# Expert items and attention pieces placed by a table of slots

## The edit

- The items of an experts step are placed by a table `AT`, and those of steps 8 to 11 by another, `TAIL`. On GpSimd they were in a plain order and are in slots now.
- The attention layer is cut into nine pieces a pair ("pre", "scale", "turn", "raw", "norm", "yx", "kq", "max", "exp" and "main", where "yx" is GpSimd's alone). The table `ATTN` gives each a slot, counted from the first slot of step 8 of the experts layer before; slots under 128 lie in its steps 8 to 11, those from 128 on behind it. Some of its tiles and PSUM banks are others.
- The scores of each pass are issued one slot at a time, each waiting for the exponential (or maximum) of two slots before; the matmuls of the two passes alternate.
- The high bf16 part of q and k is written by ScalarE from PSUM, where VectorE copied it from the f32 tile.
- The routing arithmetic has 5 VectorE instructions in place of 9 behind the reduction.

```diff
@@ -46,9 +46,59 @@
 WROW = B2_AT + P
-def first_slot(b):
-
-    return 15 + 2 * b
+AT = {"x_stats": 0, "x_moments": 0, "max1": 3, "div2": 6, "div3": 7, "z": 12, "z_stats": 13, "z_moments": 13, "q_mid":
+      11, "k_mid": 15, "acc": 14, "acc_stats": 17, "acc_moments": 17, "max0": 17, "take0": 24, "div0": 21, "div1": 24,
+      "x_add": 29, "take1": 30, "key": (21, 24, 25, 27, 28), "place": (30, 31, 31, 33), "m1T": 0, "turn2": 6, "turn3":
+      8, "x_turn": 7, "q": 9, "anT": 9, "k": 11, "wo": 12, "v": 13, "xd0": 14, "xd1": 14, "up": (15, 17, 19, 21, 23,
+      25, 27), "down": (18, 20, 21, 24, 27, 28, 30), "m0T": 17, "turn0": 19, "turn1": 24, "ranks": 30, "y": (4, 5),
+      "yt": 7, "qev": 9, "kev": 12, "anc": 9, "vev": 12, "zn": (17, 18), "en": (21, 22), "xt0": 13, "xt1": 14, "relu":
+      (15, 17, 19, 21, 23, 25, 27), "x_rstd": 0, "scatter": 2, "gather": 2, "v1": 4, "weights": 7, "rest1": (6, 14),
+      "z_rstd": 14, "rest2": (16, 17), "acc_rstd": 19, "xs": 20, "eg": 20, "yr": 28}
...
+TAIL = {"x_stats": 0, "x_moments": 0, "max1": 9, "div2": 6, "div3": 7, "z": 12, "z_stats": 13, "z_moments": 13, "q_mid":
+        13, "k_mid": 15, "acc": 11, "acc_stats": 16, "acc_moments": 19, "max0": 17, "take0": 24, "div0": 19, "div1": 24,
+        "x_add": 29, "take1": 30, "key": (21, 24, 25, 28, 28), "place": (30, 31, 31, 33), "m1T": 1, "turn2": 5, "turn3":
+        7, "x_turn": 7, "q": 6, "anT": 9, "k": 14, "wo": 12, "v": 13, "xd0": 14, "xd1": 15, "up": (15, 17, 19, 21, 23,
+        25, 27), "down": (18, 20, 21, 24, 27, 28, 30), "m0T": 18, "turn0": 21, "turn1": 24, "ranks": 30, "y": (4, 5),
+        "yt": 8, "qev": 9, "kev": 12, "anc": 9, "vev": 14, "zn": (17, 18), "en": (21, 22), "xt0": 13, "xt1": 15, "relu":
+        (15, 17, 19, 21, 23, 25, 27), "x_rstd": 4, "scatter": 0, "gather": 4, "v1": 4, "weights": 5, "rest1": (11, 14),
+        "z_rstd": 14, "rest2": (16, 17), "acc_rstd": 16, "xs": 20, "eg": 20, "yr": 29}
...
+ATTN = {
+    33: ((0, "pre"),),
+    39: ((0, "scale"), (0, "turn"), (0, "raw")),
+    44: ((1, "pre"),),
+    47: ((0, "norm"), (1, "scale"), (0, "yx"), (1, "turn"), (1, "raw"), (0, "kq")),
+    58: ((2, "pre"),),
+    61: ((2, "scale"), (1, "norm"), (1, "yx"), (0, "max"), (2, "turn"), (2, "raw"), (0, "exp"), (0, "main"), (3,
+        "pre")),
+    68: ((1, "kq"),),
+    70: ((3, "scale"),),
+    71: ((2, "yx"), (2, "norm"), (1, "max"), (3, "turn"), (1, "exp"), (3, "raw"), (1, "main"), (2, "kq")),
+    76: ((4, "pre"),),
+    78: ((4, "scale"),),
+    79: ((3, "norm"), (2, "max"), (4, "turn"), (2, "exp"), (4, "raw"), (2, "main")),
+    80: ((3, "yx"),),
+    87: ((5, "pre"),),
+    90: ((5, "scale"), (3, "kq")),
+    93: ((4, "norm"), (3, "max"), (4, "yx"), (5, "turn"), (3, "exp"), (5, "raw"), (3, "main"), (5, "yx")),
+    104: ((4, "kq"),),
+    106: ((6, "pre"),),
+    107: ((6, "scale"), (5, "norm"), (4, "max"), (6, "turn"), (4, "exp"), (6, "raw"), (4, "main"), (5, "kq")),
+    128: ((7, "pre"),),
+    130: ((7, "scale"), (6, "norm")),
+    131: ((6, "yx"), (5, "max"), (7, "turn"), (5, "exp"), (7, "raw"), (5, "main"), (6, "kq")),
+    132: ((7, "norm"), (6, "max"), (7, "yx"), (6, "exp"), (6, "main"), (7, "kq")),
+    133: ((7, "max"), (7, "exp"), (7, "main")),
+}
+EXPERTS_AT = 133
...
-        LEADS = {"linear": {(PAIRS, i): i - 2 for i in range(PAIRS - 1)},
-                 "experts": {(PAIRS + 2, 28): -2, (PAIRS + 3, 8): -1}}
+        LEADS = {(PAIRS, i): i - 2 for i in range(PAIRS - 1)}
...
+                def early_attn(n, i):
+                    for q, piece in ATTN.get((n - PAIRS) * SLOTS_H + i, ()):
+                        follower(q, q % 2, piece)
...
+                elif name == "attn":
+                    for at in sorted(ATTN):
+                        if at >= 4 * SLOTS_H:
+                            if at == EXPERTS_AT:
+                                start_next()
+                            for q, piece in ATTN[at]:
+                                step(q, q % 2, piece)
...
-                    if pre:
+                            if pre and i == slot["rest1"][h]:
+                                pool.wait_ge((A.qev, A.kev)[h], c + 2)
+                                pool.tensor_tensor(qkr[h][:, :], qk32[h][:, :], PQ[h][:, 0, :],
+                                                   ALU.subtract).then_inc(A.r1, 1)
...
+                        if pre and i == slot["qev"]:
                             act.wait_ge(A.q, c + 2)
                             if later(c * 2 + 2):
                                 act.wait_ge(A.r1, c * 2 + 2)
+                            if later(c * 192 + 192):
+                                act.wait_ge(A.scr, c * 192 + 192)
+                            act.activation(PQ[0][:, 0, :], ahead(n)[1][:, :], ACT.Identity, bias=wt("bq")[:, 0:1],
+                                           scale=float(D1) ** -0.5)
...
@@ -1440,31 +1519,32 @@
                     b, s, q = i // 16, i % 16, c * 32 + (i - 32)
                     if att:
-                        if later(q):
-                            pe.wait_ge(A.e, q)
+                        if later(q - 1):
+                            pe.wait_ge(A.e, q - 1)
                         if s == 0:
                             pe.wait_ge((A.ml0, A.ml1)[b], c * 32)
                             pe.wait_ge(A.vcopied, c)
-                        for kt in range(2):
-                            for a in range(2):
-                                r = slice(64 * a, 64 * a + KROWS)
-                                last = pe.matmul(bank[1 + a][:, kt * T:(kt + 1) * T],
-                                                 KS[1 - par][r, b, s // 2, kt * P:(kt + 1) * P],
-                                                 QS[1 - par][r, b, s // 2, :], start=True, stop=True)
-                        last.then_inc(A.s, 2)
                     if mx:
-                        qt, g = s // 8, s % 8 // 2 * 2
-                        if later(c * 32 + i):
-                            pe.wait_ge(A.red, c * 32 + i)
+                        if later(c * 32 + (i - 1)):
+                            pe.wait_ge(A.red, c * 32 + (i - 1))
                         if s == 0:
                             pe.wait_ge((A.qkl0, A.qkl1)[b], c * 64 + 64)
-                        for u in range(2):
-                            for a in range(2):
-                                r = slice(64 * a, 64 * a + SLOTS * D1)
-                                last = pe.matmul(bank[3 + a][:, u * T:(u + 1) * T],
-                                                 QS[par][r, b, g + u, qt * P:(qt + 1) * P],
-                                                 KS[par][r, b, g + u, :], start=True, stop=True)
-                        last.then_inc(A.mx, 2)
+                    for k in range(2):
+                        if att:
+                            r = slice(64 * (s % 2), 64 * (s % 2) + KROWS)
+                            last_s = pe.matmul(bank[1 + s % 2][:, k * T:(k + 1) * T],
+                                               KS[1 - par][r, b, s // 2, k * P:(k + 1) * P],
+                                               QS[1 - par][r, b, s // 2, :], start=True, stop=True)
+                        if mx:
+                            qt, g, a = s // 8, s % 8 // 2 * 2, 1 - s % 2
+                            r = slice(64 * a, 64 * a + SLOTS * D1)
+                            last_m = pe.matmul(bank[3 + s % 2][:, k * T:(k + 1) * T],
+                                               QS[par][r, b, g + k, qt * P:(qt + 1) * P],
+                                               KS[par][r, b, g + k, :], start=True, stop=True)
+                    if att:
+                        last_s.then_inc(A.s, 1)
+                    if mx:
+                        last_m.then_inc(A.mx, 1)
...
-                        if i % 2 == 0:
-                            scores(c, par, i, mx, att)
-                        if att and i == 1:
...
+                shared = {"turned": 0, "summed": 0}
+
+                def step(q, par, piece):
+                    if piece == "max":
+                        pe.wait_ge(V.kqc, q * 2 + 2)
+                        if q > 0:
+                            pe.wait_ge(V.pc, q * 2)
                         for t in range(TP):
-                            last = pe.matmul(bank[5 + t // 2][:, (t % 2) * T:(t % 2) * T + T],
...
+                    if piece == "turn":
+                        pe.wait_ge(F.norm, q + (TOLD + 1))
+                        if q == 0:
+                            pe.wait_ge(A.ocopied, 4 * PAIRS)
+                        if shared["summed"]:
+                            pe.wait_ge(x_of[xp], shared["summed"] + base[xp])
                         for t in range(TP):
-                            last = pe.transpose(bank[0][:, t * P:(t + 1) * P], YV[par][:, t, :], ident)
+                            last = pe.transpose(bank[5][:, t * P:(t + 1) * P], YV[par][:, t, :], ident)
                         last.then_inc(F.turned, 1)
```

(85 more changed lines are left out.)

415 lines of the change are left out of this document (223 added, 192 removed).

## The program it belongs to

```python
x = x + 0.5 * _L0_ffn_ref(_layernorm(x), ...)
x = x + _L0_attn_ref(_layernorm(x), ...)
x = x + 0.5 * _L0_ffn_ref(_layernorm(x), ...)
x = x + 0.5 * _L1_ffn_ref(_layernorm(x), ...)   # "experts", run 0
x = x + _L1_attn_ref(_layernorm(x), ...)        # "attn"
x = x + 0.5 * _L1_ffn_ref(_layernorm(x), ...)   # "experts", run 1
...
# _L1_ffn_ref: 16 heads of 8 channels, 4 experts of width 512
probs = jax.nn.softmax(scores, axis=-1)
attn = jnp.einsum('bhqk,bkhd->bqhd', probs, v).reshape(B, T, D_MODEL) @ Wo + bo
x = _layer_norm(src + attn, ln1_g, ln1_b)
keys = (x @ router_w + router_b)[..., 0]
expert_idx = jnp.remainder(jnp.floor(keys).astype(jnp.int32), N_EXPERTS)
for e in range(N_EXPERTS):
    h = jax.nn.relu(x @ W1[e] + b1[e])
    ff_out = ff_out + jnp.where((expert_idx == e)[..., None], h @ W2[e] + b2[e], 0.0)
return _layer_norm(x + ff_out, ln2_g, ln2_b)
...
# _L1_attn_ref: one head of 128 channels, k, q and v each projected and layer-normed
values, k, q = _proj_ln(x, Wv, ...), _proj_ln(x, Wk, ...), _proj_ln(x, Wq, ...)
attn = jax.nn.softmax(jnp.einsum('blc,bLc->blL', k, q), axis=-1)
return jnp.einsum('blL,bLc->blc', attn, values) + x
```

## Baseline

| what | value |
|---|---|
| median of 3 runs | 1754.19 us (1751.3 to 1757.44) |
| the profiled execution, time and span | 1755.1 us, 1753.1 us |
| PE busy | 1215.3 us (69%) |
| DVE busy | 963.5 us (55%) |
| ACT busy | 798.3 us (46%) |
| POOL busy | 689.4 us (39%) |
| chain that ended last, by engine | PE 43%, DVE 21%, issue 12%, ACT 10%, POOL 4%, DMA 3% |

### Profiler output for the unedited kernel

One profiled execution on the slowest core, in us unless ns is written; L12 is line 12 of the kernel. 1 busy time (PEld: TensorE's weight loads), 2 busy tenths in 40 slices (PEclk: granted clock), 3 DMA queues, 4 the chain that ended last, 5 costly groups with the idle time before them and its releaser, 6 DMA issues.

```text
span 1753.1 us, 30060 instructions
## 1 busy us (share of the span) xinstructions
PE 1215.3 (69%) x10624; PEld 794.4 (45%) x10624; DVE 963.5 (55%) x3088; ACT 798.3 (46%) x1817; POOL 689.4 (39%) x679
## 2 busy tenths in 40 slices
PE   4688888885356788778767537663667788777753
PEld 3466656554113255445546524441234455444543
DVE  5345556555256766667633267845666576665321
ACT  3444454433125566556654302231555566555522
POOL 4223333346111326443434357651124344534252
PEclk9878889886558798889887767766877889889866
DMA  7000000000222233333222200002223323331133
GB/s 223 1 2 1 2 1 1 2 1 2 72 74 74 83 128 123 95 110 119 76 69 74 80 11 1 0 16 97 85 65 125 114 91 118 123 112 55 39 95 101
DMA packets 116332, 116.62 MB, mean 67 GB/s; under 512 B 9288, under 2 KB 100040, under 8 KB 116040
## 3 DMA queue, kind: packets, MB, share of 16 engines
q1 hardware_dynamic: 105184, 77.99, 14.3%
q0 software_dynamic: 11008, 36.81, 6.4%
HBM read 73.01 MB, written 42.15 MB: 66 GB/s over the span
## 4 chain that ended last, share of the span: by engine, by line
PE 43%; DVE 21%; issue 12%; ACT 10%; POOL 4%; another core or an unknown queue 4%; DMA 3%; SPq 2%; ACTq 0%; DVEq 0%; POOLq 0%
DVE NM L1988 7%; PE bank L1435 6%; PE bank L1398 5%; PE bank L1412 4%; PE bank L1464 4%; PE bank L1451 3%; PE bank L1173 2%; ACT HB L1013 2%; PE bank L1231 2%; PE bank L1539 2%; ACT PBS L1037 1%; PE bank L1202 1%; DVE st L1887 1%; PE bank L1631 1%
## 5 line engine op out<-in xcount | busy, mean ns | idle before, releaser
L1988 DVE TENSOR_REDUCE NM<-bank 128x2 f32<-128x512 f32 x512 | 346.1, 686 | 299.3 <-PE bank L1464 248.4
L1037 ACT ACTIVATE PBS<-bank 128x512 f32<-128x512 f32 x512 | 287.5, 599 | 341.2 <-PE bank L1451 288.4
L682 POOL TENSOR_TENSOR rs<-ve,half 128x4 f32<-128x4 f32 x88 | 90.4, 1027 | 499.9 <-DVE ve L1896 359.3
L1464 PE MATMUL bank<-KS,QS 48*128 48x256 bf16 x1024 | 119.1, 318 | 130.9 <-DVE NM L1988 93.6
L1451 PE MATMUL bank<-QS,KS 50*128 50x256 bf16 x1024 | 113.1, 304 | 90.7 <-ACT PBS L1037 44.8
L1435 PE MATMUL bank<-PBS,V 128*32 128x256 f32 x2048 | 168.8, 456 | 2.4 <-ACT PBS L1037 2.4
L1464 PEld LDWEIGHTS bank<-KS,QS 48*128 48x128 bf16 x1024 | 43.9, 103 | 184.7 <-DVE NM L1988 140.4
L1451 PEld LDWEIGHTS bank<-QS,KS 50*128 50x128 bf16 x1024 | 30.6, 97 | 187.8 <-issue 111.0
L779 POOL DMA_INDIRECT scr_x<-XS,POS x64 | 63.8, 997 | 103.4 <-DVE POS L1955 84.5
L1398 PE MATMUL bank<-XT,W 128*128 128x128 f32 x512 | 82.9, 312 | 27.7 <-ACT HB L1013 26.9
L910 ACT ACTIVATE DB<-bank 128x512 f32<-128x512 f32 x64 | 38.5, 602 | 130.9 <-PE bank L1187 130.8
(11 more groups left out here) (304 smaller groups left out, 2749.1 us busy)
## 6 DMA issues: line engine op xcount, KB each, us to landing
QS<-scr_q SPq DMA_DIRECT2D x64, 192.0 KB
KS<-scr_k SPq DMA_DIRECT2D x64, 192.0 KB
XD<-scr_x SPq DMA_DIRECT2D x16, 448.0 KB
scr_q<-PQ SPq DMA_DIRECT2D x32, 192.0 KB, 2.2
scr_k<-PQ SPq DMA_DIRECT2D x32, 192.0 KB, 2.2
scr_q<-PQ SPq DMA_DIRECT2D x32, 128.0 KB, 2.1
scr_k<-PQ SPq DMA_DIRECT2D x32, 128.0 KB, 2.1
scr_y<-YB SPq DMA_DIRECT2D x16, 256.0 KB
```

The lines of the kernel that those rows point to most:

```text
L682: pool.tensor_tensor(rs_[:, :], ve_[:, :], half[:, 0:ve_.shape[1]], ALU.pow).then_inc(rstd_sem, 1)
L1037: act.activation(PB[i % PB_SLOTS][:, :, :], bank[1 + i % 2][:, :].rearrange("p (k t) -> p k t", k=2), ACT.Exp).then_inc(A.e, 1)
L1464: last = pe.matmul(bank[3 + a][:, u * T:(u + 1) * T], QS[par][r, b, g + u, qt * P:(qt + 1) * P], KS[par][r, b, g + u, :], start=True, stop ...
L1988: dve.tensor_reduce(NM[:, 2 * b + qt, h:h + 3:2], bank[3 + i % 2][:, :].rearrange("p (u t) -> p u t", u=2), AX_X, ALU.max, negate=True).th ...
```

## Expected

The prediction took order and waiting, not a full engine, to bound the kernel where the change acts: 1754 us less 62 for the attention and 55 for the scores gives 1637 us, with a range of 1580 to 1700.

## On the chip

Run time went down by 3.7%.

The kernel after takes 1686.92 us (median of 8 runs, 1682.12 to 1691.29) against 1751.61 us before (8 runs): a ratio of 0.963, with a 95% interval of 0.9611 to 0.9648. That is 64.7 us faster. The profiled execution has a span of 1680.7 us, 72.4 less than the one of before, so the traces show some 8 us more than the medians.

What follows compares the result with a forecast made beforehand.

Steps and rivals of the forecast that it cites:

- The term for the scores: Score passes: one-slot issue fills one bank while the other is read; 40% of TensorE's 138 us idle, 55 us gained.
- The term for the attention: Attention behind the first experts layer: five pairs move into its tail; 92 us saved, 30 added, net 62 us less.
- three paces of a pair: Attention left behind the tail: pair 7's latency with pieces of two others, estimated at 50 us.
- VectorE's new work there: Experts' tail: takes in five eighths of the attention's work, 60 us of VectorE, against 70 us idle.
- the allowance for a fixed order: Experts' tail: each engine's order is fixed and pieces' waits hold up the experts' items, so 30 us added.
- the forecast's tail of 143 us: First experts layer, pair 4's add to pair 7's: 113 us before, with 30 us added for the attention pieces.
- the forecast's rival: Attention pieces stall the tail beyond their saving, single-slot scores only move TensorE's waits: about 1775 us; chance of slower 0.04.
- Copies and routing: Copies moved to ScalarE and shorter routing: worth about nothing, as TensorE does not wait for them.

Runs made afterwards that it cites:

- run 0: Not a follow-up run: the first of the two experts layers within one execution of the kernel; its full steps up to pair 4's add took 224.5 us before, 207.7 after.

## Review

### Why the forecast of a faster kernel held, and why its sum did not

**The direction and the range were right; the forecast gain of 117 us was nearly twice the measured 64.7.** 1637 us had been forecast, with 1580 to 1700 as the range; 1686.92 was measured. The two terms of the sum, 62 us for the attention and 55 for the scores, measured about 15 and 11; that the total came as near as it did is luck, owed to a gain that was not in the sum.

**The main cause of the gain was not in the sum.** The forecast looked for it in the attention's overlap and in the one-slot scores, and left out, without a word, that the other items of an experts layer's full steps (0 to 7) change their slots. With the old slots put back for these steps the kernel took 1717.1 us, 30.2 more: the table of slots is the largest single part of the change's gain. With the old slots and scores issued two slots at a time together it took 1727.1 us, 40.2 more, so these two reorderings carry about 40 of the 64.7 us. In the full steps of the first experts layer TensorE idled 52.8 us before, 46.1 with the old slots put back, and 38.9 to 41.7 in four traces with the new ones. It isn't one group of items: the experts' and routing items alone in their old slots cost 8.7 us, the attention heads' items alone 7.1, and the whole table about twice their sum. Two small moves are in neither group, and no run separates them from what the groups do together.

**The term for the scores, 55 us, was mis-sized.** It was read from TensorE's idle time of 138 us ahead of the scores. Scores issued one slot at a time gained 10.6 us when put alone into the kernel before, and the kernel after lost 11.2 us when they were issued two slots at a time again. The mechanism is there: the whole idle time ahead of scores fell by 32 us with this alone (221.6 to 149.7 + 39.8 = 189.5). But idle time of an engine is not time of the kernel. In the full steps of the first experts layer in that run TensorE idled 6.7 us less and was busy 6.9 us longer at a lower granted clock (0.83 for 0.86), and the stretch took 224.7 us for 224.5. That trace gains 9.0 and 3.0 us in the stretches up to the first pair's add of the two experts layers, and 2.9 us in the second layer's full steps.

**The term for the attention, 62 us, measured 15.2.** Five of the eight attention pairs were to be finished in the experts' tail, between the experts' adds of pair 4 and pair 7. What lies behind this tail fell by 83.0 us, to 58.6; the forecast had 50, three paces of a pair of "about 17 us", where its own division gives 17.8. The failing step is the tail: it was to grow by 30 us and grew by 67.8, from 112.7 to 180.4. Two sizes in it were off. VectorE's new work there was counted as 60 us, five eighths of what was seen behind the tail. But part of the attention stood in the tail before (VectorE was busy 42.9 us there, 22.6 in the same tail of the second experts layer), and pieces of pairs 5 and 6 went in beside the five: VectorE's busy time rose to 119.6 us, so by 77. And the allowance for a fixed order was too small: the forecast's tail of 143 us with 103 us of work left VectorE idle for 40 us, and it idled 60.8. With all attention behind the tail, the tail took 98.5 us and the kernel 1732.2; each of pairs 2 to 4 in the tail adds 11 us to it and takes 17 from behind. The overlap does pay (45.3 us against having none), so the forecast's rival, in which the pieces stall the tail by more than they save, did not come. But the kernel before already had 25.7 of the 40.9 us by which tail and attention shorten from no overlap to that of the kernel after (279.9, 254.2 and 239.0 us). The 15.2 us are read from traces; no run put the old placing of the attention back.

**A part of the tail's growth is a collision.** The attention's scaling of pair 1 on VectorE took 8.53 us beside two large GpSimd operations. Placed ahead of them it took 1.11 us, and the tail shrank by 7.3 us in the trace; what the kernel gains stays open (5.5 us by medians, 0.2 by ratios to the kernel before on the same chip). The Trainium skill, in "GPSIMD Engine Reference", section "1. Specifications", says that GpSimd's interfaces to SBUF, the on-chip memory, are shared with VectorE and that the two contend when VectorE runs in a mode with two ports or reads two inputs from SBUF. The trace agrees that they contend, with 8.53 us beside the GpSimd operations and 1.11 ahead of them; in which mode the scalings ran, no row shows.

**The waits are of a fixed order.** TensorE sat idle for 15.11 us ahead of the four transposes that needed this scaling, and ran nothing between. The Trainium skill, in "TensorE: Matmul & The Clock Gate", section "Step-by-step: what each phase is for", says that only weight loads are pulled ahead there while the matmuls stay in program order; this wait agrees. TensorE's two largest waits in the tail of the kernel after (us in total, number of waits, the longest) are both for attention pieces:

```profile
PE bank L1709 <- DVE Y L536: 33.9, 4, 15.1
PE bank L1743 <- POOL PBS L925: 11.2, 1, 11.2
```

The tail without attention has neither of these 45.1 us; it waits 19.6 us for the DMA that brings the sorted tokens, and the tail with attention does not. That the tail's growth comes from such waits in general is argued from them only; no run took the order away.

**Copies and routing were counted as nothing.** No run took them back alone. With the old table and two-slot scores the kernel is still 24.5 us faster than the kernel before (1751.6 - 1727.1), and 15.2 of it are the attention's in the traces. The rest, about 9 us, belongs to the copies on ScalarE, the shorter routing, the tail's own table and the attention's pieces beyond the trace's 15.2, or to the spread of that run (1718.0 to 1740.0).

### What to carry to other kernels

Idle time of the busiest engine bounds what a change can give; it doesn't say what it will give, since the work can take longer or the wait turn up elsewhere. For an overlap, sum the work of the busiest engine that really lands in the target stretch, the part included that stands there already, and count as a gain only what exceeds that part. In a pipeline of fixed order the slots of small items can be worth more than the structure of the large ones, and should be tried as a whole: two groups worth 7 and 9 us alone were worth 30 together with two small moves beside them. And one trace is one execution: the same full steps took 207.7 to 213.1 us in four traces, so a gain of a few us in a stretch needs more than one.

### What the runs showed of the hardware that was not expected

- Four VectorE scalings of 128 columns from SBUF took 8.53 us beside GpSimd's elementwise operations of 3.52 and 3.41 us, and 1.11 us when they came ahead; single ones of them reached 3.57 us, where the median is 0.34. They seem to be held for whole GpSimd operations rather than slowed: the second and third ended at 937.37 and 940.86 us, each within 0.1 us of the end of a GpSimd operation (937.28 and 940.78).
- TensorE's granted clock differed between orders of nearly the same work: in the full steps of run 0 it was 0.86 before, 0.83 with one-slot scores alone, 0.84 with the old table and 0.88 to 0.90 in four traces with the new one. These are mixes of its two levels, 1.2 and 2.4 GHz. The same 1607 matmuls of that stretch were busy for 171.7 us at 0.86 before and for 178.6 at 0.83 with one-slot scores alone.
